# Feed-forward of a decoder block: a tile's gates and products first, its butterflies as one block behind them

## What was changed

On VectorE, in step t: the eight gate and product operations of tile t (with the small scales of tile t+2 among them) come first, then the maxima and scales of tile t-2, then all three butterfly levels and the sums of tile t itself. Before, the levels of tile t-1 stood between the gates of tile t, and the sums of tile t-1 behind them. For the last tile VectorE also makes the differences; GpSimd's wait for the others is now on VectorE's sums. On TensorE the second rotation of tile t-2 stands between the two halves of the gates of tile t, and the down transposes of a tile are no longer split. The bank tables follow: for tiles 2 and 3 the up results of groups 2 and 3 share the banks of groups 0 and 1, and the last tile's rotation has banks 4 to 7 as the other tiles have.

```diff
@@ -67,10 +67,10 @@
 
 FRONT_BANK = [7, 6, 0, 7]
 GATE_BANK = [1, 3, 1, 3]
-UP_BANK = [[2, 4, 5, 6], [2, 4, 5, 6], [2, 0, 6, 2], [2, 0, 6, 7]]
-HIDDEN_BANK = [[4, 5, 6, 7], [4, 5, 6, 7], [4, 5, 6, 7], [2, 3, 4, 5]]
-DOWN_T_BANK = [[2, 3], [2, 3], [0, 6], [0, 6]]
-DOWN_BANK = [1, 0, 1, 7]
+UP_BANK = [[2, 4, 5, 6], [2, 4, 5, 6], [2, 0, 2, 0], [2, 0, 2, 0]]
+HIDDEN_BANK = [[4, 5, 6, 7], [4, 5, 6, 7], [4, 5, 6, 7], [4, 5, 6, 7]]
+DOWN_T_BANK = [[2, 3], [2, 3], [2, 3], [2, 3]]
+DOWN_BANK = [1, 0, 1, 0]
 
 SEMAPHORES = """
 x_in0 x_in1 x_in2 x_in3 in_ident in_ctx in_wk in_wq in_wv in_rope in_wuk in_wuqT in_wuv in_wox0 in_wox1 in_wox2 in_wox3
@@ -659,9 +659,6 @@
             def ffn_hidden_rotate(t):
 
                 for g in range(FG):
-                    if t and g == FG - 1:
-
-                        ffn_down_transposes(t - 1, (0,))
                     b = HIDDEN_BANK[t][g]
                     take(b)
                     pe.wait_ge(sems["hid_sum" if g < 2 else "hid_diff"], t + 1)
@@ -817,14 +814,14 @@
                     ffn_integers(t + 1)
                 if t + 2 < NT:
                     transposes_of_xn(8 + t + 2, FRONT_BANK[t + 2])
+                if 2 <= t < NT + 2:
+                    ffn_hidden_rotate(t - 2)
                 if t < NT:
                     ffn_gate_up(t, (2, 3))
-                if 2 <= t < NT + 2:
-                    ffn_hidden_rotate(t - 2)
                 if t + 2 < NT:
                     ffn_rotate(t + 2)
                 if t >= 3:
-                    ffn_down_transposes(t - 3, (1,) if t < NT + 2 else (0, 1))
+                    ffn_down_transposes(t - 3, (0, 1))
                     ffn_down(t - 3)
 
         @block.scalar
@@ -1309,6 +1306,11 @@
                 a = hid_b[t % 2]
                 dve.tensor_tensor(hid[t % 3][:, 0:FC // 2, :], a[:, 0:FC // 2, :], a[:, FC // 2:FC, :], ALU.add
                                   ).then_inc(sems["hid_sum"], 1)
+
+            def hidden_differences(t):
+                a = hid_b[t % 2]
+                dve.tensor_tensor(hid[t % 3][:, FC // 2:FC, :], a[:, 0:FC // 2, :], a[:, FC // 2:FC, :], ALU.subtract
+                                  ).then_inc(sems["hid_diff"], 1)
 
             def ffn_maxima2(t):
                 for g in range(FG):
@@ -1441,38 +1443,29 @@
                     if t == 0:
                         ffn_ln(3)
                     scaled_gate(t, 1)
-                if 1 <= t <= NT:
-                    high_level(t - 1, 0)
-                if t < NT:
                     if t == 0:
                         ternary(2, 3)
                     hidden(t, 0)
-                if t + 2 < NT:
-                    ffn_xt_low(t + 2)
-                if t < NT:
+                    if t + 2 < NT:
+                        ffn_xt_low(t + 2)
                     scaled_gate(t, 2)
-                if 1 <= t <= NT:
-                    high_level(t - 1, 1)
-                if t < NT:
                     hidden(t, 1)
                     if t == 0:
                         ternary(2, 2)
                     scaled_gate(t, 3)
                     hidden(t, 2)
-                if 1 <= t <= NT:
-                    high_level(t - 1, 2)
-                if t + 2 < NT:
-                    ffn_scales(t + 2)
-                if t < NT:
+                    if t + 2 < NT:
+                        ffn_scales(t + 2)
                     hidden(t, 3)
-                if t in (2, 4):
+                if 2 <= t < NT + 2:
                     ffn_maxima2(t - 2)
                     ffn_scales2(t - 2)
-                if 1 <= t <= NT:
-                    hidden_sums(t - 1)
-                if t in (3, 5):
-                    ffn_maxima2(t - 2)
-                    ffn_scales2(t - 2)
+                if t < NT:
+                    for level in range(3):
+                        high_level(t, level)
+                    hidden_sums(t)
+                    if t == NT - 1:
+                        hidden_differences(t)
                 if t >= 5:
                     ffn_int2T(t - 3)
                 if 4 <= t < NT + 2:
@@ -1609,15 +1602,15 @@
                         step(last)
 
             def hidden_differences(t):
-                pool.wait_ge(sems["low_half"], t + 1)
-                pool.wait_ge(sems["high_half"], t + 1)
+                pool.wait_ge(sems["hid_sum"], t + 1)
                 a = hid_b[t % 2]
                 pool.tensor_tensor(hid[t % 3][:, FC // 2:FC, :], a[:, 0:FC // 2, :], a[:, FC // 2:FC, :], ALU.subtract
                                    ).then_inc(sems["hid_diff"], 1)
 
             for t in range(NT):
                 low_half(t)
-                hidden_differences(t)
+                if t < NT - 1:
+                    hidden_differences(t)
 
 
 def _tables(np):
```

## What the kernel has to compute

```python
def fwht(x):              # normalized Walsh-Hadamard along the last axis: log2(n) butterfly levels
    ...
def act_quant(x):         # 127 / absmax per token, round
    ...
def h_bitlinear(x, w):
    xq = act_quant(fwht(x))
    wq = weight_quant(w)  # ternary: -1, 0, 1 times a mean
    return jnp.einsum('bsh,oh->bso', xq, wq)
# H, I = 512, 2048; 512 tokens on a core
gate = h_bitlinear(hidden_states, w_gate)
up = h_bitlinear(hidden_states, w_up)
return h_bitlinear(jax.nn.silu(gate) * up, w_down)
```

## The kernel as it stood

| what | value |
|---|---|
| median of 3 runs | 362.04 us (361.06 to 363.64) |
| the profiled execution's own time | 359.13 us |
| its span, slowest core | 357.6 us (cores: 345.8 to 357.6) |
| VectorE busy, 276 to 291 us | 14.83 of 15.00 us |
| VectorE busy, 291 to 306 us | 14.97 of 15.00 us |
| VectorE busy, 306 to 321 us | 14.83 of 15.00 us |
| VectorE busy, 321 to 336 us | 14.76 of 15.00 us |
| TensorE busy, same stretches | 12.99, 11.11, 10.17, 12.15 us |
| granted TensorE clock, same stretches | 1.00, 0.77, 1.00, 1.00 |
| GpSimd busy, same stretches | 8.16, 12.83, 10.44, 12.22 us |

### Profiler output for the unedited kernel

The page is one execution under the profiler, slowest core; times in us unless marked ns, Lnnn a source line. Parts: engine busy times, 40 slices in busy tenths (PEclk is TensorE's granted clock), DMA queues, the critical chain, the costliest instruction groups (busy, mean ns, idle before and its releaser), DMA issues.

```text
span 357.6 us, 5066 instructions; the slowest of 8 cores (345.8 to 357.6 us)
## 1 busy us (share of the span) xinstructions
PE 314.4 (88%) x2018; PEld 221.7 (62%) x2018; DVE 267.3 (75%) x354; ACT 162.4 (45%) x198; POOL 146.2 (41%) x106
## 2 busy tenths in 40 slices
PE   5999999958989799799799999998999769767795
PEld 5888888422453223234477777887889759764462
DVE  3588005975599899764544988796979999999972
ACT  1712231245575577497272390673243423434461
POOL 2288220010006587404441982405104658849400
PEclk9899859975696999899899999999999996999999
DMA  7999999999800903024000550200000000000001
GB/s 157 279 291 242 140 155 272 167 376 315 262 5 13 326 18 119 1 63 84 2 0 2 147 176 32 87 32 0 0 3 2 3 0 2 2 2 29 0 31 59
DMA packets 17222, 34.82 MB, mean 97 GB/s; under 512 B 1872, under 2 KB 6480, under 8 KB 15920
## 3 DMA queue, kind: packets, MB, share of 16 engines
q1 hardware_dynamic: 16672, 33.46, 35.7%
q0 software_dynamic: 528, 1.05, 1.0%
HBM read 28.67 MB, written 1.05 MB: 83 GB/s over the span
## 4 chain that ended last, share of the span: by engine, by line
PE 52%; DVE 23%; DMA 9%; POOL 5%; issue 5%; ACT 3%; SPq 1%; ACTq 0%; DVEq 0%; POOLq 0%
PE ps L558 7%; PE ps L560 5%; PE ps L559 5%; DMA wox_sb<-in_wox 5%; PE ps L495 3%; PE ps L550 3%; PE ps L467 3%; DVE negmax L1142 3%; PE ps L421 3%; DMA wk_sb<-in_wk 3%; PE ps L591 2%; PE ps L477 2%; DVE sg L1277 2%; DVE hid_b L1300 2%; PE ps L435 2%
## 5 line engine op out<-in xcount | busy, mean ns | idle before, releaser
L1142 DVE TENSOR_REDUCE negmax<-ps 128x2 f32<-128x1024 f32 x32 | 36.8, 1215 | 32.2 <-PE ps L477 32.2
L884 ACT ACTIVATE pt<-ps 128x1024 f32<-128x1024 f32 x32 | 31.5, 1023 | 20.1 <-PE ps L495 11.0
L1564 POOL TENSOR_TENSOR psum<-pt,pt 128x1024 f32<-128x1024 f32 x4 | 12.6, 3152 | 43.1 <-ACT pt L884 32.1
L477 PE MATMUL ps<-ks,qs 96*128 96x512 f32 x64 | 24.0, 494 | 1.7 <-DMA qs<-parts 1.1
L495 PE MATMUL ps<-qs,ks 98*128 98x512 f32 x64 | 23.6, 484 | 1.9 <-DVE negmax L1142 0.9
L495 PEld LDWEIGHTS ps<-qs,ks 98*128 98x128 f32 x64 | 11.9, 216 | 20.4 <-ACT pt L884 15.9
L669 PE MATMUL ps<-had_sb,hid 128*128 128x128 f32 x128 | 16.4, 280 | 8.0 <-DVE hid L1288 2.7
L860 ACT ACTIVATE wst<-wst 128x2048 f32<-128x2048 f32 x12 | 23.0, 1913 | 0.3
L654 PE MATMUL ps<-fqT,gate_w 128*128 128x128 bf16 x256 | 18.6, 231 | 4.5 <-DVE sg L1277 4.4
L477 PEld LDWEIGHTS ps<-ks,qs 96*128 96x128 f32 x64 | 12.9, 225 | 14.2 <-DVE negmax L1142 6.8
L930 ACT ACTIVATE sgate<-sg 128x512 f32<-128x512 f32 x16 | 10.0, 631 | 24.5 <-DVE sg L1277 24.5
(11 more groups left out here) (191 smaller groups left out, 840.3 us busy)
## 6 DMA issues: line engine op xcount, KB each, us to landing
wox_sb<-in_wox SPq DMA_DIRECT2D x8, 512.0 KB, 15.8
wst<-in_gateT SPq DMA_DIRECT2D x4, 1024.0 KB, 21.2
wst<-in_upT SPq DMA_DIRECT2D x4, 1024.0 KB, 6.5
wst<-in_downT SPq DMA_DIRECT2D x4, 1024.0 KB, 6.2
qs<-parts SPq DMA_DIRECT2D x12, 256.0 KB, 16.9
wuqT_sb<-in_wuqT SPq DMA_DIRECT2D x1, 1536.0 KB, 12.8
ks<-parts SPq DMA_DIRECT2D x6, 256.0 KB, 13.4
xcur<-in_x SPq DMA_DIRECT2D x4, 256.0 KB, 5.3
```

What stands on the lines that cost most here:

```text
L477: mm = pe.matmul(ps[:, b0 + u, :], qs[0:96, h + u, t * P:(t + 1) * P], ks[0:96, h // 2, :], start=True, stop=True)
L884: act.activation(pt[j % 6][:, :], ps[:, b0:b0 + 2, :].rearrange("p b q -> p (b q)"), ACT.Exp, scale=SELF_SCALE).then_inc(sems["probs"], 1)
L1142: dve.tensor_reduce(negmax[:, t, h:h + 2], ps[:, b0:b0 + 2, :], AX.X, ALU.max, negate=True).then_inc(sems["smax"], 1)
```

## On the chip

New time over old: 1.0265, so slower.

| | before | after |
|---|---|---|
| time, median of 4 runs | 362.51 us (361.06 to 363.64) | 371.81 us (370.55 to 371.88) |
| ratio to before | 1 | 1.0265 (95%: 1.0232 to 1.0299) |
| the profiled execution's own time | 359.13 us | 370.55 us |
| span, slowest core | 357.6 us | 368.9 us |

What follows compares the result with a forecast made beforehand. The prediction took VectorE to bound the loop, busy 59.4 of 60 us from 276 to 336 us. Its terms summed to +5.4 us, taken as +4 for overlap, giving 366 us, range 360 to 371.

Steps and rivals of the forecast that it cites:

- contention with GpSimd: VectorE's butterflies in the loop: excess from GpSimd's reads falls from about 13 us to 8, a gain of about 5.
- step 1, gates behind the block: TensorE in step 1 waits about 7 us for a gate, then a lower clock delays VectorE's scales: 3 us lost.
- tiles 2 and 3, gates: With one bank pair fewer for up, gate 3 waits behind a product: 1.6 us per tile, 3 in all.
- differences on VectorE: The last differences, now made on VectorE, cost 1.2 us.
- gaps between the bare levels: On VectorE the bare butterfly levels drain between them: 1 us lost.
- last rotation waits for rounding: The last rotation, which started behind the sums, now waits for the rounding of tile 2: about 1.2 us lost.
- work behind the last rotation: The down work of tile 2 now follows the last rotation: 1 us more.
- taken off for overlap: From the summed +5.4 us the prediction took +4, since some of the waits overlap.

## Review

### Why the kernel became slower, and what the prediction had wrong

The main cause: VectorE, which before never waited for TensorE's gate matmuls, now waits 10.4 us for others in the loop (on the slowest core: 7.9 for the gate matmuls, 1.5 for the first rotation of tile 3, 1.0 for ScalarE's copy ahead of it; 8.4 to 10.4 us over the cores), and the loop is 10 us longer. The first gates of a tile stand behind the whole butterfly block (levels and sums) of the tile before. TensorE and ScalarE take their work in program order and have next to nothing that does not hang on these gates, so both run dry during the block, and VectorE waits for them after it. With the first two gates put ahead of the block the waits fell to 5.6 us and the ratio from 1.0265 to 1.0131 (365.45 us): half of the loss. With nothing moved but one ScalarE copy in step 2 the kernel took 367.25 us (1.0185). TensorE's new order and bank tables have a part of their own in the loss: alone, under VectorE's old order, they took 364.71 us (1.0098).

The prediction was 366 us, with 360 to 371 as its range; 371.81 was measured. It had the direction and most of the mechanisms, but not the longest wait. Its terms against what was measured on the slowest core:

| term | forecast | measured |
|---|---|---|
| contention with GpSimd | -5 | -7.3 (butterfly lines 32.9 to 25.6 us) |
| step 1, gates behind the block | +3 | +3.6 (1.04 + 1.06 + 1.53) |
| tiles 2 and 3, gates | +3 | +6.8 (4.39 + 1.54 and 0.86) |
| differences on VectorE | +1.2 | +1.2 |
| gaps between the bare levels | +1 | +2.0 |
| last rotation waits for rounding | +1.2 | +1.2 |
| work behind the last rotation | +1 | +1.6, of it 1.4 the lower clock |
| taken off for overlap | -1.4 | none seen |

- **The step that failed** is the third: "tiles 2 and 3 have one bank pair fewer for up, so gate 3 waits behind a product: 1.6 us each". That chain was read from the bank tables and exists: the waits of gate 3 (the last of a tile's four groups), which the term meant, were 1.54 and 0.86 us. In step 2 another came on top, which the prediction did not follow: the rotation of tile 0 was now ahead of the gates, its last group needed bank 7, bank 7 was held until ScalarE's copy, the copy stood behind the SiLUs of the tile's first gates, and those stood behind the block. TensorE waited 4.8 us for it, then worked at the lower clock (1.92 instead of 1.06 us per sixteen matmuls), and VectorE waited 5.9 us in that step where 1.6 were forecast. Moving the copy ahead of the SiLUs took those 5.9 us down to 0.9, with the shared banks left as they were (over the eight cores, from 4.7 to 5.9 us down to 0.9 to 2.3); putting the rotation back behind the gates did away with the same wait. So the chain through ScalarE cost some 3 to 5 us, for which the prediction had nothing. The shared banks cost less than forecast: at the full clock 0.9 us of waiting were left per tile, and in them the up matmuls started 1.3 us after the gate matmuls where 0.9 us is the distance without a wait, so about 0.4 us are the banks' and the rest is the late gate.
- **Step 1 was right**, in cause and nearly in size: 3 us were forecast for TensorE waiting for a gate behind the block and working at the lower clock after it, and VectorE waited 2.6 to 4.0 us over the cores. The order and the clock both count. When filler matmuls kept TensorE busy through the gap (too many of them, so that kernel took 372.85 us), the work from the gates of group 2 to the end of the first rotation took 5.5 instead of 7.8 us. In the changed kernel a wait of 7.8 us was followed by a granted clock of 0.50, the lower level of 1.2 GHz: sixteen matmuls started 1.66 us, and the next sixteen 1.71 us, ahead of those after them, 104 to 107 ns each. The page "TensorE: Matmul & The Clock Gate" of the Trainium skill (section "Wait — 56ns, not 53.3ns?") has 106.7 ns for a matmul of 128 columns at that level and about 56 ns at 2.4 GHz; this trace agrees, with 104 to 107 and, at full clock, 0.89 us for sixteen, 56 ns.
- **The gain was undersized.** With GpSimd's half started during the gates, VectorE's butterfly lines lost 7.3 us instead of 5 on this core; over the eight cores it was 5.2 to 7.3 us. The excess over bare operations (0.68 us a half level, 1.22 us the sums) was 11.7 us before in these lines, where the prediction summed 13, and 4.4 us were left where 8 were forecast. The gate and product operations, which have one operand in PSUM, kept their 0.68 us while GpSimd worked. The page "SBUF — State Buffer" of the Trainium skill (section "SBUF: two separate sides") calls the port pair that VectorE and GpSimd share an exclusive lock: a VectorE operation with two SBUF inputs contends for it with a GpSimd operation that reads SBUF, and whichever starts first has it for its whole length. The trace fits: a half level was 0.69 us or, with GpSimd at work, up to 1.75 us, and only operations that read SBUF alone were stretched.
- **The gaps between levels** were undersized by half. In the block one half level starts 0.72 us after the one ahead when it must wait for its result, and 0.60 us after it otherwise; with the gap ahead of the sums (0.18) and at the last product (0.11 to 0.19) that is 0.5 to 0.6 us a tile. Less the 0.2 us that the levels of the last tile lost in this way before, it is 2.0 us in all.
- **The allowance for overlap was wrong.** The prediction's terms summed to 5.4 us and it took 4. These waits stand one behind another on VectorE, and no overlap is to be seen. The measured terms sum to 9.1 us, where the loop of this core became 10.0 us longer (9.3 us by the medians). Of the other 0.9 us, 0.5 lie between the first gates behind a block and their product, 0.18 us in each of three steps.
- **One term came near by luck.** The 1 us for work behind the last rotation was forecast for the down matmuls of tile 2, which now follow it. Of the 1.6 us measured, 1.4 are the lower clock, at which the rotation took 5.20 us. On core 5 it took 3.84 us behind the same wait, and from its start to the last output operation it was 14.4 us, against 14.2 before: so the down matmuls cost about 0.2 us.

That the busy time fell (VectorE 267.3 to 263.3 us over the span) and the time rose is one and the same story: contention inside operations was exchanged for idle time between them. With the rotation put back behind the gates, and the block kept, the kernel took 368.20 us (1.0207): TensorE then idled 6.6 and 4.3 us in steps 2 and 3. That kernel's loop was 2.4 to 4.2 us shorter than the changed kernel's 97.8 us, and with the rotation between the gates but the copy ahead of the SiLUs it was 3.5 to 6.1 us shorter. So the rotation's new place costs mainly through the copy that it waits for, and does not explain the whole result.

What stays open: the parts do not add up exactly (1.0207 for the block with the rotation behind, 1.0098 for TensorE's part alone, 1.0265 together), and no run gave VectorE's block its old bank tables, so their share is known only from the waits. Nor did a run combine the earlier gates with the earlier copy: what of the other half of the loss would then be left was not measured. The waits that stay with the gates ahead point at the shared banks in step 2 (1.8 us) and at the rotation of tile 1, which waits 4.6 us for the rounding of tile 0, in step 3 (2.3 us).

### What to carry to other kernels

When the busiest engine's work is put in order, put first what other engines need to go on, and the work whose result is needed latest behind it, even if operations are then stretched by contention: on the slowest core 7.3 us of contention were saved here and 10.4 us of waits paid. Before an engine's block is moved, follow every in-order engine through it, banks included: ask for each what it can still do while the block runs. A short copy that stands behind work of the block, here 0.59 us on ScalarE, can hold a bank and with it the whole chain.

### What the runs showed of the hardware that was not expected

- In the changed kernel TensorE's 32 matmuls of the last rotation took 5.20 to 5.47 us on six cores and 3.84 us on two, behind the same wait of 2.54 or 2.55 us and the same work; the granted clock in it was 0.72 on the slowest core and 1.00 on core 5. Whether a wait lowers the clock can't be read from its length alone, and the difference made about 1.4 us between the loops of these cores.
- A 128x128 matmul of 32-bit ones, written once, is recorded as two, 0.11 us each at full clock; 56 of them took 12.67 us.
